# A two-layer state-space and convolution kernel: the selective scan takes states 5 to 15 over fewer positions, and its row loop is split into two loops with loaded end counts

### What is the reference?

```python
def _ssm_scan(u, W_x, W_dt, b_dt, A_log, D_param):
    x_dbl = u @ W_x
    dt = x_dbl[..., :DT_RANK]                       # DT_RANK 12, D_STATE 16
    B_mat = x_dbl[..., DT_RANK:DT_RANK + D_STATE]
    C_mat = x_dbl[..., DT_RANK + D_STATE:]
    dt = softplus(dt @ W_dt + b_dt)
    A = -exp(A_log)                                 # A_log = 8 * log(1..16)
    log_dA = einsum('bld,dn->bldn', dt, A)
    dB_u = einsum('bld,bln->bldn', dt, B_mat) * u[..., None]
    log_decay = cumsum(log_dA, axis=1)
    decay = exp(log_decay)
    h = decay * cumsum(dB_u / (decay + 1e-12), axis=1)
    y = einsum('bldn,bln->bld', h, C_mat)
    return y + u * D_param
y = scan(s1) + scan(s2)[:, ::-1] + ...              # rows, rows reversed, columns, columns reversed
```

### Which lines change?

The states 1 to 4 keep positions 0 to 20 in part 0, and the states 5 to 15 take positions 0 to 11 there (528 elements in a partition instead of 960). Part 1 now holds what was left out. The flag for part 1 asks whether states 5 to 15 are alive at position 11, or states 1 to 15 at position 20. Each list of jobs is run in blocks of equal size, in engine loops where a block is long enough, and unrolled otherwise. The row loop becomes two: rows with states 1 to 15, then heads alone; each loop's end is a register loaded from the flags, which are now 0 or 32. There are two more small reductions in each head.

```diff
+TP, TN = 20, 11
+LATE = 5
+    BLOCKS = (((1, LATE, 0, TP, REST), (LATE, NS, 0, TN, REST)),
+              ((LATE, NS, TN, TP, NS - LATE), (1, LATE, TP, TC, REST + NS - LATE), (LATE, NS, TP, TC, REST)))
...
+        short_decays = sb("short_decay", [P, 2, CT, SEG, TN + 1])
...
-            with eng.Fori(0, HH // CHUNK_GROUP) as group:
-                with eng.If_ne(any_live, 0):
-                    with eng.Fori(0, CHUNK_GROUP) as i:
-                        c = group * CHUNK_GROUP + i
-                        with eng.If_ne(any_live, 0):
-                            head(c)
-                            with eng.If_ne(rest_live, 0):
-                                rest(c, 0)
...
+            with eng.Fori(0, rest_stop) as i:
+                c = eng.snap(i % HH)
+                head(c)
+                rest(c, 0)
+                settle(eng, flags_ready, c + 1)
+                eng.reg_load(more_live, flags[0:1, 0:1])
+                with eng.If_ne(more_live, 0):
+                    rest(c, 1)
                 eng.nop()
+                settle(eng, flags_ready, c + 1)
+                eng.reg_load(rest_stop, flags[0:1, 1:2])
+                eng.reg_load(live_stop, flags[0:1, 2:3])
+                eng.reg_alu(done, done, 1, ALU.add)
+            with eng.If_lt(done, live_stop):
+                with eng.Fori(done, live_stop) as i:
+                    c = eng.snap(i % HH)
+                    head(c)
+                    settle(eng, flags_ready, c + 1)
+                    eng.reg_load(live_stop, flags[0:1, 2:3])
...
+        def run(eng, start, stop, unit):
+            pairs = (stop - start) // 2
+            if pairs > 1:
+                with eng.Fori(start, start + 2 * pairs, 2) as at:
+                    unit(at, (start + 1) % 2)
+                    unit(at + 1, start % 2)
+                start += 2 * pairs
+            for at in range(start, stop):
+                unit(at, (at + 1) % 2)
...
-                dve.tensor_reduce(min_cum[:, :, :], cum[:, :, :, TP:SW:TC - TP].rearrange("p k s e -> p e k s"), AX.X, ALU.min
+                dve.tensor_reduce(min_cum[:, 0:2, :], cum[:, :, :, TN:TP + 1:TP - TN].rearrange("p k s e -> p e k s"), AX.X, ALU.min
                                   ).then_inc(score_steps, 1)
+                dve.tensor_reduce(min_cum[:, 2, :], cum[:, :, :, TC], AX.X, ALU.min).then_inc(score_steps, 1)
...
-                dve.tensor_reduce(score[:, :], slowest[:, :, :], AX.X, ALU.max).then_inc(score_ready, 1)
+                dve.tensor_reduce(score[:, 0:1], slowest[:, 0:2, :].rearrange("p j k -> p (j k)"), AX.X, ALU.max).then_inc(score_ready, 1)
+                dve.tensor_reduce(score[:, 1:3], slowest[:, 2:4, :], AX.X, ALU.max).then_inc(score_ready, 1)
...
-                dve.tensor_scalar(flags[:, :], top[:, :], DEAD, None, ALU.is_gt).then_inc(flags_ready, 1)
+                dve.tensor_scalar(flags[:, :], top[:, :], DEAD, float(HH), ALU.is_gt, ALU.mult).then_inc(flags_ready, 1)
```

More of the change, by code:

```diff
@@ L37 @@
 SW = TC + 1
-PARTS = ((0, 20), (20, 32))
-TP = 20
-SETUP = 5
+TP, TN = 20, 11
+LATE = 5
+SETUP = 6
 GUARD = 1e-12
 HALF_LOG_GUARD = 13.815510557964274
-CHUNK_GROUP = 8
 EXP_AND_TANH, SQRT, EXP_AND_LN, SILU = 0, 3, 6, 18
@@ L402, in selective_scans @@
     REST = NS - 1
+    BLOCKS = (((1, LATE, 0, TP, REST), (LATE, NS, 0, TN, REST)),
+              ((LATE, NS, TN, TP, NS - LATE), (1, LATE, TP, TC, REST + NS - LATE), (LATE, NS, TP, TC, REST)))
+    JOBS = [[(n, lo, hi) for start, stop, lo, hi, since in blocks for n in range(start, stop)] for blocks in BLOCKS]
+    PARTS = ((0, TP), (TN, TC))
     with ExitStack() as ctx:
@@ L407, in selective_scans @@
         a_neg, a_half = sb("a_neg", [P, CT, NS]), sb("a_half", [P, CT, NS])
-        a_slow = sb("a_slow", [P, 2, CT])
+        a_slow = sb("a_slow", [P, 3, CT])
         half_ident = sb("half_ident", [P, P])
@@ L454, in selective_scans @@
         gate0, drive0, h0 = (split(v[:, 0:CT * SEG * n], n) for v, n in ((gate_space, TC), (drive_space, SW), (h_space, SW)))
-        drives = [split(drive_space[:, p * CT * SEG * (TP + 1):(p + 1) * CT * SEG * (TP + 1)], TP + 1) for p in range(2)]
-        h = split(h_space[:, 0:CT * SEG * (TP + 1)], TP + 1)
+        width = lambda n: TN if n <= TN else TP
+        half_drive = CT * SEG * (TP + 1)
+        drives = lambda p, n: split(drive_space[:, p * half_drive:p * half_drive + CT * SEG * (width(n) + 1)], width(n) + 1)
+        decays_of = lambda p, n: (short_decays if n <= TN else decays)[:, p, :, :, :]
+        h_of = lambda n: split(h_space[:, 0:CT * SEG * (width(n) + 1)], width(n) + 1)
         gates = lambda p, n: split(gate_space[:, p * CT * SEG * TP:p * CT * SEG * TP + CT * SEG * n], n)
@@ L459, in selective_scans @@
         for_tiles = lambda v, n: v[:, 0:SEG * n].rearrange("p (s w) -> p s w", w=n)[:, None, :, :].broadcast_to([P, CT, SEG, n])
[L461 to L465, removed]
         def columns(part, r):
-            return slice(TC - PARTS[part][1], TC - PARTS[part][0]) if r % 2 else inside(part)
-        def unit_of(c, part, n):
-            return (2 * c + part) * REST + n - 1
-        def rows(eng, head, rest):
-            any_live, rest_live, more_live = (eng.alloc_register(f"live_{what}_{eng.engine}") for what in ("any", "rest", "more"))
-            for reg in (any_live, rest_live, more_live):
-                eng.reg_mov(reg, 1)
-            with eng.Fori(0, HH // CHUNK_GROUP) as group:
-                with eng.If_ne(any_live, 0):
-                    with eng.Fori(0, CHUNK_GROUP) as i:
-                        c = group * CHUNK_GROUP + i
-                        with eng.If_ne(any_live, 0):
-                            head(c)
-                            with eng.If_ne(rest_live, 0):
-                                rest(c, 0)
[L487 to L495, removed]
-                eng.nop()
@@ L498, in states, with first_unit, block_starts @@
[L498 to L502, removed]
+            return slice(TC - PARTS[part][1], TC - PARTS[part][0]) if r % 2 else slice(*PARTS[part])
+        def first_unit(c, part):
+            return c * (len(JOBS[0]) + len(JOBS[1])) + part * len(JOBS[0])
+        def block_starts(part):
+            starts = [0]
+            for start, stop, lo, hi, since in BLOCKS[part]:
+                starts.append(starts[-1] + stop - start)
+            return starts
@@ new lines, in run, with state @@
+        def run(eng, start, stop, unit):
[7 more added lines that the diff above has]
+                unit(at, (at + 1) % 2)
+        def state(v, n):
+            return v[:, n, :, :] if isinstance(n, int) else v[:, bass.ds(n, 1), :, :].rearrange("p o k s -> p (o k) s")
@@ new lines, in a_column @@
+        def a_column(v, k, n):
+            return v[:, k, n:n + 1] if isinstance(n, int) else v[:, k, bass.ds(n, 1)]
+        def rows(eng, head, rest):
+            done, rest_stop, live_stop, more_live = (
+                eng.alloc_register(f"rows_{what}_{eng.engine}") for what in ("done", "rest", "live", "more"))
+            eng.reg_mov(done, 0)
+            with eng.Fori(0, rest_stop) as i:
[6 more added lines that the diff above has]
+                    rest(c, 1)
+                eng.nop()
+                settle(eng, flags_ready, c + 1)
[8 more added lines that the diff above has]
+                    eng.reg_load(live_stop, flags[0:1, 2:3])
+            eng.nop()
@@ L518, in rest, with unit @@
             def rest(c, part):
[L519 to L531, removed]
+                before, starts = first_unit(c, part), block_starts(part)
+                for (first, stop, lo, hi, since), begin, end in zip(BLOCKS[part], starts, starts[1:]):
+                    n_in = hi - lo
+                    def unit(at, p):
+                        drive = drives(p, n_in)
+                        pool.wait_ge(weighed[1], before + at + 3)
+                        here = drive[:, :, :, 1:1 + n_in]
+                        pool.tensor_tensor(here, here, dtu[:, :, :, lo:hi], ALU.mult).then_inc(driven[1], 1)
+                        pool.wait_ge(saved[1], before + at + REST + 1 - since)
+                        pool.tensor_tensor(drive[:, :, :, 0], state(carry, at + first - begin), ones, ALU.mult
+                                           ).then_inc(driven[1], 1)
+                    run(pool, begin, end, unit)
             for k in range(CT):
@@ L612, in rest, with gate @@
             def rest(c, part):
-                n_in = length(part)
-                here = slice(1 + PARTS[part][0], 1 + PARTS[part][1])
-                def gate(n, p):
+                before, last_job = first_unit(c, part), len(JOBS[part]) - 1
+                def gate(n, span, p):
+                    lo, hi = span
                     for k in range(CT):
-                        last = act.activation(gates(p, n_in)[:, k, :, :], cum[:, k, :, here], ACT.Tanh, bias=t.half_log_guard[:, :],
```

(131 more changed lines are left out.)

2 lines of the change are left out of this document (1 added, 1 removed).

### Where does the old version spend its time?

The page is one execution under the profiler, slowest core; times in us unless marked ns, Lnnn a source line. Parts: engine busy times, 40 slices in busy tenths (PEclk is TensorE's granted clock), DMA queues, the critical chain, the costliest instruction groups (busy, mean ns, idle before and its releaser), DMA issues.

```text
span 672.1 us, 5381 instructions
## 1 busy us (share of the span) xinstructions
PE 543.4 (81%) x1448; PEld 259.8 (39%) x1448; DVE 561.0 (83%) x581; ACT 331.6 (49%) x478; POOL 176.2 (26%) x126
## 2 busy tenths in 40 slices
PE   2999999764687767445897999997989889686896
PEld 1444444332343333212432444443434454344542
DVE  2799999497999969993687798999999999989563
ACT  4354545469766616581756675335224621533250
POOL 5000000112778831125385110000053204211410
PEclk9999999765668877556999999998789989889799
DMA  9100000000000000005200000000000001000103
GB/s 245 45 0 1 0 0 0 1 0 0 0 0 1 0 2 0 0 0 133 55 0 0 1 0 1 0 0 0 1 0 0 1 15 32 0 1 0 47 7 88
DMA packets 3744, 11.46 MB, mean 17 GB/s; under 512 B 412, under 2 KB 808, under 8 KB 3720
## 3 DMA queue, kind: packets, MB, share of 16 engines
q1 hardware_dynamic: 2960, 9.87, 5.5%
q10 hardware_dynamic: 760, 1.30, 0.7%
HBM read 8.02 MB, written 3.15 MB: 17 GB/s over the span
## 4 chain that ended last, share of the span: by engine, by line
PE 36%; DVE 13%; issue 2%; ACT 2%; DVEq 0%; ACTq 0%
PE t_out_ps L1367 10%; PE t_ring L1358 6%; PE t_conv_ps L1423 6%; PE t_ring L1408 5%; DVE y L1657 5%; DVE t_ema_h L1663 2%; PE t_conv_ps L1465 2%; PE t_conv_ps L1330 2%; PE t_var_ps L1349 1%; DVE t_ema_w L1663 1%; PE t_mean_ps L1336 1%; PE t_conv_ps L1388 1%; PE t_out_ps L1345 1%; PE t_ring L1345 1%; DVE y L1723 1%
## 5 line engine op out<-in xcount | busy, mean ns | idle before, releaser
L1657 DVE SCALAR_TENSOR_TENSOR y<-t_pad,inner_params,y 128x1024 f32<-128x1024 f32 x64 | 91.7, 1436 | 1.8
L1367 PE MATMUL t_out_ps<-y,inner_params 128*96 128x512 f32 x180 | 81.9, 605 | 2.2 <-DVE u L1734 2.2
L263 DVE SCALAR_TENSOR_TENSOR u<-c_pad,inner_params,u 128x1024 f32<-128x1024 f32 (+1 forms) x64 | 82.0, 1281 | 2.0
L1051 POOL TENSOR_TENSOR t_sum_y<-y 128x512 f32<-128x512 f32 x12 | 23.5, 1959 | 167.5 <-DVE y L1717 149.8
L194 PE MATMUL c_conv<-c_pad,c_diag 128*128 128x512 f32 x144 | 63.3, 595 | 0.0
L1423 PE MATMUL t_conv_ps<-t_pad,t_diag 128*128 128x512 f32 x144 | 63.0, 594 | 0.0
L1358 PE MATMUL t_ring<-xz,model_params 96*128 96x512 f32 x96 | 46.5, 628 | 16.7 <-PEq L403 15.9
L713 PE MATMUL ssm_ps_y<-ssm_hc,inner_params 128*128 128x320 f32 x90 | 41.0, 612 | 22.5 <-DVE ssm_hc L877 22.3
L525 POOL TENSOR_TENSOR ssm_drive<-ssm_drive,ssm_dtu 128x960 f32<-128x960 f32 x15 | 49.8, 3322 | 26.4 <-DVE ssm_drive L864 26.4
L744 DVE TENSOR_TENSOR_SCAN ssm_h<-ssm_decay,ssm_drive 128x1008 f32<-128x1008 f32 (+1 forms) x24 | 54.7, 2278 | 1.5 <-POOL ssm_drive L527 1.1
L1408 PE MATMUL t_ring<-t_xn,model_params 96*128 96x512 f32 x96 | 50.1, 666 | 4.8 <-ACT t_xn L1140 2.7
(11 more groups left out here) (184 smaller groups left out, 1036.2 us busy)
## 6 DMA issues: line engine op xcount, KB each, us to landing
u<-in_x SPq DMA_DIRECT2D x4, 768.0 KB, 10.1
xn<-in_x SPq DMA_DIRECT2D x3, 768.0 KB, 15.4
out<-u SPq DMA_DIRECT2D x3, 768.0 KB, 4.3
inner_params<-in_inner_params SPq DMA_DIRECT2D x1, 769.0 KB, 8.7
out<-u SPq DMA_DIRECT2D x2, 384.0 KB, 3.0
model_params<-in_model_params ACTq DMA_DIRECT2D x2, 288.0 KB, 8.5
xn<-in_x ACTq DMA_DIRECT2D x1, 384.0 KB, 5.5
xn<-in_x SPq DMA_DIRECT2D x1, 384.0 KB, 5.0
```

What stands on the lines that cost most here:

```text
L263: dve.scalar_tensor_tensor(out, window, t.conv_w0[:, c, k:k + 1], out, ALU.mult, ALU.add).then_inc(taps_done[c], 1)
L1051: pool.tensor_tensor(here, line(b, half, 0), line(b, half, 1), ALU.add).then_inc(sum_y_done, 1)
L1367: last = pe.matmul(place[:, m, :], w[:, k, m * MP:(m + 1) * MP], part(b, half, k), start=(k == 0), stop=(k == CT - 1))
L1657: dve.scalar_tensor_tensor(here, window, t.conv_w1[:, c, k:k + 1], here, ALU.mult, ALU.add).then_inc(taps_done[c], 1)
```

### How fast was the old version?

| what | value |
|---|---|
| profiled execution, its own time | 673.98 us |
| span in the profile | 672.1 us |
| busy: TensorE, VectorE, ScalarE, GpSimd | 543.4, 561.0, 331.6, 176.2 us |
| L744 VectorE scan, 128x1008 and 128x528, x24 | 54.7 us, mean 2278 ns |
| L525 GpSimd multiply, 128x960, x15 | 49.8 us, mean 3322 ns |
| L713 TensorE add of the products, x90 | 41.0 us, mean 612 ns |
| granted TensorE clock, 168 to 247 us | 0.76 |
| VectorE busy, 168 to 247 us | 72.69 of 79.00 us |

### What did the forecast say?

VectorE was taken to bound the fifteen units before, ScalarE the short ones after. Savings of 18.6, 1 and some 2 us, against costs of 1.3 and 1, gave about 20 us net: 653 us, between 645 and 661.

### What happened to the run time?

The edit saved 3.6% of the run time.

The kernel takes 647.67 us (646.83 to 648.3) where it took 672.83 (a fourth execution was added to the three above): a ratio of 0.9636, 95% interval 0.9603 to 0.9669, or 25.2 us less.

What follows compares the result with a forecast made beforehand.

Steps and rivals of the forecast that it cites:

- Fifteen units in a row, each on the path: Row 0 of the scan: fifteen units follow one another, 77.8 us, 5.19 each; what a unit loses leaves the path whole.
- A short unit at about 3.5 us, bound by ScalarE: Row 0, eleven shortened units: VectorE falls to about 2.7 us, ScalarE becomes the bound at about 3.5; saving 18.6 us.
- The last products added faster (1 us): End of the scan in row 0: adding the last products was to take 1 us less.
- The row loop closes without the walk over dead rows, some 2 us: Gap ahead of the next stage: not stepping over 29 dead rows saves some 2 of its 6.39 us.
- Two small reductions in three heads (1.3 us) and a second copy of the head (1 us): Row heads: added reductions cost 1.3 us, and a jump into a second copy of the head's code 1 us.
- Terms that simply add: Whole kernel: the savings and costs of short states and row loops were summed to a net of about 20 us.
- The way to the other side, part 1 running at a cost of some 100 us: If states 5 to 15 live at position 11, part 1 runs 26 more units, some 755 us; chance 6 in 100.

### Why was the prediction right, and which of its terms were not?

The forecast was 653 us (645 to 661); 647.67 was measured. The main cause is that eleven of the fifteen states in row 0 scan 11 positions and not 20. A state is one unit of work that passes through four engines, and the stretch of fifteen units went from 77.82 to 57.99 us, 19.8 of the 25.2 us. A further 5.8 us are the gap between the scan and the next stage, from 6.39 to 0.58 us, which the new row loops closed. The rest nearly cancels. With the old row loop put back (4 groups of 8 rows, with a test for each row) the short states bring only 6.2 us, for a reason given below.

*Fifteen units in a row, each on the path: right.* The prediction took their time off the end whole. The next stage began 25.65 us earlier, and the span fell by 25.6. The mean of 5.19 us a unit before the change held something else, though: four of the fifteen scans on VectorE were stretched (4.15 us in place of 2.25), by 7.6 us together (41.4 us busy less 15 x 2.25). After the change one was, by 1.0 us. So by estimate some 6.6 of the 19.8 us are stretching that is gone.

*A short unit at about 3.5 us, bound by ScalarE: the time right, the bound wrong.* Eleven short units took 38.61 us (188.53 to 227.14), or 3.51 each. The estimate of ScalarE's single instructions was close (550 and 457 ns for Tanh and Exp; 529 and 436 measured). Adding their means was the wrong step, because neighbours overlap: three Tanh took 1.40 us and not 3 x 0.529, and with Exp and the carry ScalarE needs 2.81 us a unit. VectorE's share, put at 2.7 us, was 2.69 (21.55 us in eight units); GpSimd's multiply fell to 2.23 us and not with the elements to 1.8, but it doesn't bound the unit. The bound is TensorE, whose passes were not priced at all. It was busy for all of 36.29 us at a granted clock of 0.50 and takes 3.53 us for its ten instructions. With one of three Exp left out the time stayed (647.73 us), and with one of three sums on TensorE left out it fell to 643.62 us. That the two figures of 3.5 us agree was chance. In the kernel before, six passes of the sums, 320 columns each, took 1.88 us at a granted clock of 1.00 (204.3 to 206.2 us); in the kernel after, six of 176 columns take 2.13 us at 0.50. So a part of what fewer columns gave back was lost to the clock.

*The last products added faster (1 us): right.* The wait for them fell by 1.2 us, from 3.57 to 2.38.

*The row loop closes without the walk over dead rows, some 2 us: mis-sized.* It was 5.8 us. Five rows of the first group and three further groups, eight tests, are stepped over, by estimate 0.7 us each; the prediction spoke of 29 dead rows but took a third of the 6.39 us gap for the walk, without a row that said so. With the two loops alone, and all states at 20 positions, the kernel took 664.97 us beside 671.04, and the gap was 0.57 us.

*Two small reductions in three heads (1.3 us) and a second copy of the head (1 us): mis-sized, too dear.* The head of a row computes the step sizes and the flags. Rows 1 and 2, which are heads alone, together took 49.47 us (233.79 to 283.26) and 49.72 before (253.39 to 303.11), so the reductions cost nothing there. In row 0 the first state came 0.6 us later, but not because of the reductions: VectorE reached its next scan on time (149.88 us, 149.95 before) and then waited 0.88 us for TensorE, whose six passes took 4.40 us in place of 3.08 at a lower granted clock. In the kernel with short states, old loop and no code of part 1 the same reductions run, these passes take 2.84 us, and the first state comes at 168.22 us, not later than before (168.51). The start of row 1 had 2.19 us of idle time in place of 1.61; with the two loops and their second copy alone it was 1.55 us, so the copy isn't the cause. What adds the 0.6 us isn't shown.

*Terms that simply add: true of the two halves together, not of either alone, and the largest thing missed.* Short states alone in the old loop took 664.87 us, loops alone 664.97, beside 671.04; the two savings, 6.2 and 6.1 us, add to half of the 25.2 us that both together bring. The change makes the code of the states longer, above all that of part 1, the positions that are left out at first and taken only where a flag says that a state is still alive; this input never runs it. The old loop jumps over it in every turn. In the trace of short states in the old loop VectorE stood still for 4.17 us ahead of row 1, 5.03 ahead of row 2 and 11.28 ahead of the next stage, and one of the two instruction queues moved 26 packets in place of 12. Taking the code of part 1 out, and nothing that ran but its test, brought 650.15 us and 10 packets. Writing that code three times into the kernel before (twice for TensorE) took 685.09 us beside 671.45, and 26 packets. So the new loops do two things: they save 5.8 us of walking, and they spare the short states what their own longer code costs in the old loop: its three gaps are 20.48 us together there, where they were 8.00 us in the kernel before (1.61, 0 and 6.39), 12.5 us more. That the length of the code costs this time is shown by the last two kernels, which change only it (and, in one, the test for part 1), and the queue's records show more loads with it; which engine's load ended last in each gap isn't shown. Ahead of row 2 TensorE was already at work for 4.56 of the 5.03 us.

The Trainium skill has a rule that bears on this, in Runtime: NRT & Kernel Launch, section Instruction fetch mechanics: "A taken branch whose target isn't in the current 2-page window forces a DMA fetch of the target page before execution can continue". The traces agree as far as they go: three loads were recorded from 258 to 265 us, around the 5.03 us gap ahead of row 2 in the short states with the old loop, and none from 277 to 279 us in the kernel before, where that gap is 0. No run here shows the size of the window.

*The way to the other side, part 1 running at a cost of some 100 us: it did not occur.* Eleven short scans and no third form show that states 5 to 15 were dead at position 11. Its price was not measured.

### What carries over to other kernels?

When work is cut to a fraction, price every engine of the stage at the new size before naming the new bound, TensorE at its lower clock too, and take spans of neighbouring instructions from a timeline rather than adding their means. A gap between two stages that no engine's work explains is worth reading first: here the walk of a loop over rows that are already dead was 5.8 us of a gain of 25.2. Code that never runs cost time here where a loop jumped over it (13.6 us in one kernel), so a change that lengthens such code is to be counted with the loop around it, and two changes made together can bring more than the sum of each alone (25.2 us here, and 6.2 and 6.1).

### What did the runs show of the hardware?

TensorE's records leave no gap in 36.29 us, and yet the granted clock stayed at 0.50 for all of them, in the short states of the kernel after. Shortly before, from 178 to 181 us, it was 1.00 with 2.79 of 3.00 us busy. A busy row alone doesn't tell the clock. Six passes of 512 columns in the head of row 0 show what it is worth: 3.08 us at a mean granted clock of 0.90 before the change, 4.40 us at 0.63 after it.

Code that was only jumped over cost 13.6 us in one kernel (671.45 to 685.09 us) with 14 more packets, 0.11 MB, on an instruction queue.

Some scans of VectorE were stretched, beside work of GpSimd that was stretched too: in the kernel before, a scan of 1008 elements took 4.15 us in place of 2.25, while GpSimd's entry of the carry took 2.26 us in place of 0.31. With TensorE as the bound none of the eleven short scans was stretched, and one of the four long ones was (3.26 us); with a third of its sums gone two short ones were (2.49 us in place of 1.35).
